# Four GNN layers on one core: setup on two queues, 512-column sums, roots moved off GpSimd

### What is the reference?

```python
# layer 0: edge softmax of q[dst].k[src], 8 heads, + h @ Wres.T
# layer 1: out = segment_sum((h @ W)[src] * (edge_attr_16 @ edge_w), dst) + b
# layer 2: layernorm, attention, max-pooled gate, then
h2 = h_att @ W_hr + b_hr + h_skip
h2 = _layer_norm(h2, ln2_g, ln2_b)
out = elu(h2 @ W_si + b_si) + h2
# layer 3: graph convolution with self loops
deg = segment_sum(ones, col); dinv = where(deg > 0, rsqrt(deg), 0.0)
norm = dinv[row] * dinv[col]
out = relu(segment_sum((x @ W)[row] * norm, col) + b)
```

### What was edited?

Setup: the weights go out on ScalarE's queue, the edge loads come first on SyncE's; only what hangs on the inverse root waits for it; the root of the counts is made by ScalarE and VectorE; the bias parts are formed after the counts. l0m: the block's input is added by TensorE with two 512-column products of the identity, and ScalarE copies the sum out. Both `y_rows` (l1n and l2n) and `y_and_z` (l2b) add their rows with 512-column products in the place of one 128-column product for each tile. l1n: all roots move to ScalarE and VectorE, and the gain goes to GpSimd. The tables `AT` of l0m, l1n, l2n and l2b are new.

```diff
@@ setup
+                sp.wait_ge(filled, 4)
+                for dst, src in target_list:
+                    sp.dma_start(dst, src).then_inc(edges_in, 16)
+                for dst, src in source_list:
+                    sp.dma_start(dst, src).then_inc(src_in, 16)
...
-                for k in range(5):
+                for k in (0, 1, 2, 4, 3):
+                    if k == 3:
+                        sp.wait_ge(dinv_ready, 1)
...
+            @block.scalar
+            def _(act):
+                    for dst, src in loads:
+                        act.dma_start(dst, src).then_inc(loaded, 16)
+                act.preload_act_table_set("natural_log_exp_and_others")
+                act.wait_ge(parts_ready, 1)
+                for k, dst in enumerate((bias3, biassi, biashr, bias1)):
+                    for j in range(3):
+                        act.dma_start(dst[j:j + 1, :], part[:, k, j, :]).then_inc(spread, 16)
+                act.wait_ge(count_ready, 1)
+                act.activation(count_log[:, :], count[:, :], ACT.Ln).then_inc(guessed, 1)
+                act.wait_ge(guessed, 1)
+                act.activation(guess[:, :], count_log[:, :], ACT.Exp, scale=-0.5).then_inc(guessed, 1)
+                act.wait_ge(guessed, 2)
+                act.activation(guess2[:, :], guess[:, :], ACT.Square).then_inc(guessed, 1)
...
-                g.wait_ge(count_ready, 1)
-                g.tensor_tensor(tabs[:, 3, :], count[:, :], halfl[:, :], ALU.pow).then_inc(dinv_ready, 1)
...
@@ NodeNorms, l0m (sum_on_pe)
+                    def copy_x2(i, h):
+                        act.wait_ge(self.mm_ready, i * U + h + 1)
+                        wait(act, self.x2_stored[h], 16 * i)
+                        wait(act, self.var_ready[1], (i - 1) * U + h + 1)
+                        act.activation(flat(self.x2[h]), bk(0, 2), ACT.Identity).then_inc(self.x2_ready, 1)
...
+                    if self.sum_on_pe:
+                        for b in range(2):
+                            ins = pe.matmul(bk(b), ident[:, :], flat(self.x0[h])[:, 512 * b:512 * b + 512], start=False,
+                                            stop=True)
...
@@ NodeOuts, l1n (roots_on_act, gain_on_pool) and l2n
+                if self.roots_on_act:
+                    for k, n in ((0, "O_GUESSH"), (1, "O_GUESS3")):
+                        steps[n] = lambda i, h, k=k: rough_root(
+                            act, self.root_link[k], i * U + h + 1, self.small[k][h], self.var_ready[k], self.guessed[k])
...
+                    for b in range(2):
+                        pe.matmul(bk(self.by + b), ident[:, :], flat(self.x2[h])[:, 512 * b:512 * b + 512], start=True,
+                                  stop=False)
                     for t in range(W):
-                        pe.matmul(btile(self.by + t // 4, t % 4), self.hTh[h % 2][:, t, :], ident[:, :], start=True,
-                                  stop=False)
-                        ins = pe.matmul(btile(self.by + t // 4, t % 4), ident[:, :], self.x2[h][:, t, :], start=False,
-                                        stop=True)
+                        ins = pe.matmul(btile(self.by + t // 4, t % 4), self.hTh[h % 2][:, t, :], ident[:, :],
+                                        start=False, stop=t % 4 == 3)
...
-            outs = NodeOuts("l1n", phase, ctx, 0, groups, (0, 2, 4), False)
+            outs = NodeOuts("l1n", phase, ctx, 0, groups, (0, 2, 4), True)
...
-                    "ROOT": lambda i, h: inverse_root(g, root_link, i * U + h + 1, small[h], EW, var_ready, rstd_ready),
...
+                    "GUESS": lambda i, h: rough_root(act, root_link, i * U + h + 1, small[h], var_ready, guessed),
+                    "GUESS2": lambda i, h: rough_root(act, root2_link, i * U + h + 1, small2[h], var2_ready, guessed2)}
```

More of the change, by code:

```diff
@@ L218, in bass_gnn @@
             one = sb("one", [P, L], F32, ctx)
-            halfl = sb("halfl", [P, L], F32, ctx)
+            count_log = sb("count_log", [P, L], F32, ctx)
+            guess = sb("guess", [P, L], F32, ctx)
+            guess2 = sb("guess2", [P, L], F32, ctx)
             count = sb("count", [P, L], F32, ctx)
@@ L258, in bass_gnn, with source_loads, target_loads @@
             nload = len(loads)
[L260 to L265, removed]
+            def source_loads():
+                yield ints[0:FULL, 3, :], a["src"][0:FULL * L].rearrange("(p l) -> p l", l=L)
+                if REST:
+                    yield ints[FULL:FULL + 1, 3, 0:REST], a["src"][FULL * L:E].rearrange("(o l) -> o l", o=1)
+            def target_loads():
+                d = a["dst"]
+                yield ints[0:FULL, 0, :], d[0:FULL * L].rearrange("(p l) -> p l", l=L)
+                if REST:
+                    yield ints[FULL:FULL + 1, 0, 0:REST], d[FULL * L:E].rearrange("(o l) -> o l", o=1)
                 yield ints[0:1, 1, 1:L], d[0:L - 1].rearrange("(o l) -> o l", o=1)
@@ L285, in _ @@
                              ).then_inc(attr_in, 16)
[L286 to L295, removed]
                 sp.wait_ge(count_ready, 1)
-                sp.wait_ge(dinv_ready, 1)
                 for k in range(2):
                     sp.dma_start(masks[k].rearrange("(p l) -> p l", p=P), mask2[:, k, :]).then_inc(tabled, 16)
-                for k in range(5):
+                for k in (0, 1, 2, 4, 3):
+                    if k == 3:
+                        sp.wait_ge(dinv_ready, 1)
                     sp.dma_start(lin[k].rearrange("(p l) -> p l", p=P), tabs[:, k, :]).then_inc(tabled, 16)
@@ L309, in _ @@
                 sp.wait_ge(attr_in, 32)
-                sp.wait_ge(spread, 16 * 12)
                 sp.wait_ge(reloaded, 16 * 10)
                 sp.wait_ge(map_set, 16)
+            @block.scalar
+            def _(act):
+                with nc.allow_non_contiguous_dma(reason="a few columns of weights' length"):
+                    for dst, src in loads:
[11 more added lines that the diff above has]
+                act.activation(guess2[:, :], guess[:, :], ACT.Square).then_inc(guessed, 1)
+                act.wait_ge(spread, 16 * 12)
             @block.gpsimd
@@ L335, in in_head @@
                                     channel_multiplier=sign * mult).then_inc(pool_ok, 1)
[L337 to L341 removed]
+                in_head(heads, (-DH, 0, 1), 1, 4)
+                in_head(heads, (-DH, 0, 1), -1, 5)
             @block.tensor
             def _(pe):
[L345 removed]
+                pe.wait_ge(pool_ok, 6)
                 pe.wait_ge(loaded, 16 * nload)
@@ L373, in _ @@
             def _(v):
-                ch = Chain(v, link, 45)
+                ch = Chain(v, link, 46)
                 v.memset(blank[:, :], 0.0).then_inc(blanked, 1)
@@ L404, in _ @@
                               ).then_inc(gates_copied, 1)
[L405 to L414, removed]
                 ch.mark(v.scalar_tensor_tensor(out=tabs[:, 2, :], in0=more[:, :], scalar=BIG, in1=val[:, 0, :],
                                                op0=ALU.mult, op1=ALU.add))
-                ch.mark(v.tensor_copy(tabs[:, 0, :], val[:, 3, :]))
+                v.wait_ge(src_in, 16 * len(source_list))
+                ch.mark(v.tensor_copy(tabs[:, 0, :], ints[:, 3, :]))
                 ch.mark(v.tensor_copy(tabs[:, 1, :], val[:, 0, :]))
@@ L439, in _ @@
                 v.sem_inc(count_ready, 1)
+                ch.mark(v.tensor_copy(left[:, 0, :], rows[:, 0, :]))
+                ch.mark(v.tensor_copy(left[:, 2:4, :], rows[:, 2:4, :]))
+                ch.link(v.tensor_scalar(left[:, 1, :], rows[:, 1, :], 1.0, None, ALU.add))
+                for j in range(3):
+                    for k in range(4):
+                        ins = v.tensor_copy(part[:, :, j, k * C:(k + 1) * C], left[:, :, :])
+                    ch.link(ins)
+                    if j < 2:
+                        ch.link(v.tensor_tensor(left[:, :, :], left[:, :, :], part[:, :, j, 0:C], ALU.subtract))
+                v.sem_inc(parts_ready, 1)
+                v.wait_ge(guessed, 3)
+                ch.link(v.scalar_tensor_tensor(out=guess2[:, :], in0=guess2[:, :], scalar=-0.5, in1=count[:, :],
+                                               op0=ALU.mult, op1=ALU.mult))
+                v.scalar_tensor_tensor(out=tabs[:, 3, :], in0=guess2[:, :], scalar=1.5, in1=guess[:, :], op0=ALU.add,
+                                       op1=ALU.mult).then_inc(dinv_ready, 1)
                 v.tensor_copy(wqkv[:, :, :], ps[0][:, 0:3 * C].rearrange("p (k c) -> p k c", k=3))
@@ L632, in bass_gnn, with __init__ @@
         class NodeNorms:
-            def __init__(self, name, phase, ctx, first, count, on_pool):
+            def __init__(self, name, phase, ctx, first, count, on_pool, sum_on_pe=False):
                 def sem(n):
@@ L644, in ring @@
                     return [sb(f"{name}_{n}{k}", list(shape), F32, ctx) for k in range(depth)]
-                self.first, self.count, self.on_pool = first, count, on_pool
```

(61 more changed lines are left out.)

34 lines of the change are left out of this document (15 added, 19 removed).

### What did one profiled run look like?

The page is one execution under the profiler, slowest core; times in us unless marked ns, Lnnn a source line. Parts: engine busy times, 40 slices in busy tenths (PEclk is TensorE's granted clock), DMA queues, the critical chain, the costliest instruction groups (busy, mean ns, idle before and its releaser), DMA issues. The chain is left out here.

```text
span 4303.5 us, 64746 instructions
## 1 busy us (share of the span) xinstructions
PE 2995.2 (70%) x17243; PEld 2209.5 (51%) x17243; DVE 3077.6 (72%) x7282; ACT 2511.4 (58%) x5597; POOL 2805.7 (65%) x2808
## 2 busy tenths in 40 slices
PE   0777773365666588888888699999992778643333
PEld 0444441244555466666666466666661667533332
DVE  2899996788999688888888466666665777643333
ACT  0788984366666576676676476777761677510000
POOL 3777772577774466666666688888870333377777
PEclk9999997677777789889889899999995899855555
DMA  1677775688777455555555466666653778643332
GB/s 61 202 245 243 246 242 159 181 227 237 255 259 248 145 182 190 176 179 189 178 177 170 155 203 207 200 202 207 201 193 101 238 247 250 207 126 118 118 113 84
DMA packets 588190, 813.53 MB, mean 189 GB/s; under 512 B 94679, under 2 KB 375368, under 8 KB 588040
## 3 DMA queue, kind: packets, MB, share of 16 engines
q1 hardware_dynamic: 531624, 723.54, 51.7%
q0 software_dynamic: 56448, 88.63, 7.9%
HBM read 459.67 MB, written 355.45 MB: 189 GB/s over the span
## 5 line engine op out<-in xcount | busy, mean ns | idle before, releaser
L553 POOL DMA_INDIRECT l_xin<-t_n,l_index x588 | 661.4, 1125 | 197.3 <-issue 165.5
L553 POOL DMA_INDIRECT l_xin<-in_x_dram,l_index x392 | 449.9, 1148 | 141.6 <-issue 121.3
L553 POOL DMA_INDIRECT l_xin<-t_x,l_index x196 | 230.3, 1175 | 206.8 <-DVE l_index L546 144.0
L509 POOL TENSOR_TENSOR l2b_small<-l2b_small,half 128x4 f32<-128x4 f32 x98 | 116.5, 1189 | 337.6 <-DVE l2b_small L2071 337.6
L2173 ACT ACTIVATE l_hT<-ps 128x1024 f32<-128x1024 f32 x49 | 50.2, 1024 | 484.3 <-PE ps L2188 484.3
L1416 POOL DMA_INDIRECT row_map<-edge_row,scat_i x196 | 205.0, 1046 | 170.0 <-POOLq L81 106.7
L1421 POOL DMA_INDIRECT smap_i<-row_map,src_i x196 | 232.1, 1184 | 72.3 <-issue 65.6
L559 POOL DMA_INDIRECT out_dram<-l_res,l_index x196 | 205.2, 1047 | 65.3 <-issue 56.1
L2194 PE MATMUL ps<-w,l_total 128*128 128x128 f32 x392 | 101.7, 441 | 162.5 <-DVE l_total L2216 162.5
L2187 PE MATMUL ps<-ident,l_xin 128*128 128x128 f32 x196 | 84.6, 432 | 185.7 <-DMA l_xin<-t_n,l_index 185.7
L2212 DVE TENSOR_TENSOR_SCAN l_agg<-l_same,l_agg,l_hT 128x512 f32<-128x512 f32 x48 | 61.6, 1284 | 195.0 <-ACT l_hT L2173 195.0
(11 more groups left out here) (365 smaller groups left out, 10970.6 us busy)
## 6 DMA issues: line engine op xcount, KB each, us to landing
l0n_x<-in_x_dram SPq DMA_DIRECT2D x49, 512.0 KB, 4.9
hd_e<-l_hT SPq DMA_DIRECT2D x98, 256.0 KB, 2.1
t_x<-l0n_x SPq DMA_DIRECT2D x49, 512.0 KB, 5.5
t_n<-l0n_n SPq DMA_DIRECT2D x49, 512.0 KB
l0m_x<-in_x_dram SPq DMA_DIRECT2D x49, 512.0 KB, 7.5
t_x<-l0m_x SPq DMA_DIRECT2D x49, 512.0 KB, 6.9
t_n<-l0m_n SPq DMA_DIRECT2D x49, 512.0 KB
l1n_n<-t_n SPq DMA_DIRECT2D x49, 512.0 KB, 5.9
```

What stands on the lines that cost most here:

```text
L509: g.tensor_tensor(sm[:, RSTD, t], sm[:, VAR, t], half[:, t], ALU.pow).then_inc(link, 1)
L553: g.indirect_dma_start(out=dst[:, w, :], out_offset=None, in_=table, in_offset=bass.IndirectOffsetOnAxis(ap=index[:, w:w + 1], axis=0), bo ...
```

### How long did it take before?

| | us |
|---|---|
| median of 3 runs | 4304.88 (4302.82 to 4316.41) |
| the profiled execution | 4305.28, span 4303.5 |
| granted TensorE clock, mean | 0.834 |
| busy PE / PEld / DVE / ACT / POOL | 2995.2 / 2209.5 / 3077.6 / 2511.4 / 2805.7 |
| node sum of l0m on DVE (L792 l0m_x) | 59.7, 1218 ns each, x49 |
| gain of l1n on DVE (L953 l1n_u) | 59.8, 1220 ns each, x49 |
| powers on POOL, l1n_small (L509) | 186.1, 1899 ns each, x98 |
| powers on POOL, l_smallb / l_small (L509) | 77.0 / 49.3, 1571 / 1006 ns each, x49 |
| guess of one root on ACT (L607, L609, L611), in l0n | from 104.57 to 105.26 |
| its refinement on DVE (L616, L619, L622) | from 105.29 to 105.86 |

### What did the forecast say?

Each phase was given its own bound: GpSimd's power in the setup, VectorE in l0m, nothing saturated in l1n, TensorE in l2n, transfers in l2b. Savings 39 + 35 + 55 + 5 + 5 = 139 us gave 4166 us, range 4110 to 4225.

### Did it help?

Change in run time: -2.2%.

The kernel after the change took 4209.44 us (median of 4 runs, 4201.54 to 4221.77), beside 4305.26 us for the kernel before in the same rounds: a ratio of 0.9775, 95% interval 0.9757 to 0.9792. The profiled execution has a span of 4199.9 us, 103.6 less than before. The forecast was 4166 us, range 4110 to 4225: right in direction and within its range, 43 us too optimistic on the time, and partly for wrong reasons.

The account below looks back on a forecast made before the run.

Parts of the forecast that it names:

- Setup: Setup: counts near 31 us instead of 52, inverse root near 46 instead of 84, the end 39 us earlier.
- l0m: l0m: VectorE is the bound; the node sum of 1.22 us a block leaves, 60 us in 49 blocks, 35 counted.
- l1n: l1n: saturated nowhere; powers leave GpSimd, and with a new order 19.1 us a group becomes near 18: 55 us.
- l2n: l2n: TensorE alone is the bound, 780 of 780 us; 512-column products save almost nothing: 5 us.
- l2b: l2b: the phase moves by its transfers, 5 us saved.
- The strongest way to the other side: l1n: ScalarE and VectorE block each other, 21.5 us a group; with l0m's longer chain, 4350 us; chance of slower 0.03.

### Why was the prediction right, and where it was right by luck?

**The main cause.** The kernel is 103.6 us shorter in the profile because l0m lost 59.9 us, the setup 42.0 and l1n 29.9, while l2n and l2b gave back 26.1. The largest part, l0m's, comes from taking the node sum off VectorE together with an order of issue made for it: with the sum moved and the old order the phase took 654.0 us (655.8 with the copy in another slot), with the new order and the old sum 713.3, with neither 644.3, with both 584.4. VectorE was busy 90% of the phase where neither or both were changed and 81% where one was, where it stood 72.5 us for a root that ScalarE issued late, or 87.6 us for TensorE's product. The setup's part is a power of 31.74 us on GpSimd that became 1.9 us on two engines, and counts that were ready at 29.3 us instead of 52; l1n's is some 72 us that the new order brought, less 45 to 51 that the gain's move to GpSimd cost.

**Setup: right.** The forecast was 39 us from the power's removal and the earlier counts, and 42.0 came. It placed the counts near 31 and the root near 46; they stood near 29.3 and 45.6. With the power back on GpSimd and the new queues the setup took 72.6 us, with the root moved and one queue 69.5: 26 and 30 us alone, 42 together. The missing 14 us are the 14.4 us that the root waits in ScalarE's queue behind the twelve bias stores; with the root moved and one queue it started 0.4 us after the counts.

**l0m: right that VectorE is the bound, wrong size.** VectorE was busy 335 of 350 us late in the phase, and the sum's 60 us left it; the forecast counted only 35 of them, for two reasons. The first part of the phase was taken for held back by its transfers. That step failed: before the change a window of it ran at a DMA share of 0.83 and 226 GB/s, and after the change one ran at 0.94 and 266 GB/s. And GpSimd's indirect transfers were said to end only some 50 us before the phase. They were issued until 1355 us, and the phase ended at 1425.7 and not near 1407 as its description has it, so there were 71 us of room; after the change 23 us are left. The step also gave the new order table no price: it treated the 1.22 us a block as a gain that any order would return. Measured, the old order returned none of it.

**l1n: right in sign, wrong in reason.** The forecast was 55 us, from 19.1 to 18 us a group, for powers moved off GpSimd together with a new order, and it counted four roots a group moved. That was a misreading of the change, which its description repeats ("all roots move"): the last argument in l1n's call turns on the gain's move, and the two roots of the node blocks stay as powers (1752 ns each after the change); only the two roots of the edge groups move. The base was too long as well: before the change l1n's final sums came every 18.4 us (883.9 us for 48), and the forecast 18 would have been worth some 20 us, not 55; after the change they came every 17.8 us. The reason fell too. With those roots back and the gain back on VectorE, so that the new order and wide sums alone remained, l1n took 890.5 us against 963.8 before; the wide sums without the new order gave 962.9. So the order is worth some 72 us. What the old order cost can be read in the waits of VectorE, which is idle 199 us of the phase before the change and 128 with the new order alone: 82.5 us for the gathered rows and 83.1 for TensorE's last product became 10.6 and 12.9. The move of the edge roots brought 2 to 7 us on top of the order with the gain on VectorE, which is within the spread between kernels, and 20 with the gain on GpSimd. Then the gain's move took 45 to 51 us back, with the edge roots moved: VectorE was rid of 60 us of work and got 77 us of delay from GpSimd's 2.4 us instructions, and it stood idle 28 us more. The prediction booked the gain as 1.22 us a group saved. An order worth 72 us that was not priced apart and a loss of 45 or more that was booked as a gain nearly cancelled; that the phase came within 25 us of the forecast is luck.

**l2n: the wide products priced right, the order not at all.** The forecast took a 512-column product for hardly cheaper than four of 128 columns (0.86 against 0.9 us) and counted 5 us. That held: the row sum of a block took 3.69 us from its start to the next product after the change and 3.77 before, and with the old order l2n took 868.4, 859.8 and 859.7 us with wide sums, and 867.1 with narrow ones. But the phase grew by 19.3 us, and the new order alone, with narrow sums, gives 884.8. TensorE filled all of its time in the inner part before; the new order added 13 us of idle time over the whole phase (32.0 to 44.6), 12 of them in the inner 750, most of it before transposes that come right behind those of the other rows. The profile names no releaser for most of these waits. The other 7 us are busy time, which the new order also raises with narrow sums (835.1 to 842.5); why stays open.

**l2b: too small to settle.** The forecast of -5 met +6.8. Same code gave 447.5 and 456.1, and the old order with wide sums gave 427.5, 426.3 and 441.6, beside 440.7 before. Order alone 461.8. The old order looks better by some 20 us (the means with wide sums are 432 and 452, single pairs 6 to 30 apart); how much the wide sums bring stays open.

**The strongest way to the other side,** l1n growing to 21.5 us a group by blocking of ScalarE and VectorE and eating the setup's gain, did not come; the interval of l1n's final sum was 17.8 us (853.1 us for 48). But mixed parts can lose: the new orders with the old operations in l0m, l2n and l2b made the kernel 1.9% slower in spite of a setup shorter by 29.5 us.

**What stays open:** within an order table many starts changed at once, TensorE's, ScalarE's, VectorE's and the transfers'. Which of them carries l1n's 72 us was not tried. Nor is it shown how much of l0m's 713.3 us, with the new order and the sum still on VectorE, comes from TensorE's lower clock there (0.67, beside 0.77 before and 0.84 after).

### What carries over to other kernels?

Where every engine issues in a fixed order, the order has a price of its own: give it a term in the sum, and measure old and new operations each with the old and the new order. The corners came out differently here. In l0m neither part paid without the other; in l1n the new order paid 72 us without the moves; in l2n, where TensorE was busy 100% of the inner phase, the new order only cost. A kernel with setup and l0m as changed, l1n in the new order with the old places of its roots and gain, and the old orders in l2n and l2b ran in 4096.59 us, 113 us below the change as made. Before moving elementwise work from VectorE to GpSimd, ask what VectorE does meanwhile: here 60 us taken off came back as 77 us of delay.

### What did the runs show of the hardware that was not expected?

- A VectorE instruction of 128x4 elements took 1.79 us instead of 0.17 beside a 2.35 us GpSimd instruction over 128x1024; on average over 49 of them 950 ns against 172. In l1n after the change 25 of the 49 were caught, and each ended 0.02 to 0.03 us after GpSimd's instruction. VectorE instructions that read one input from PSUM kept their length in the same phase (1215 and 1217 ns on average, beside 1217 and 1217 with the gain on VectorE). The delay runs the other way as well: GpSimd's scaling of one 128x128 tile took 450 ns on average before the change and 893 after; beside VectorE's scan one took 1.42 us. That belongs to the order and not to the gain: with the new order alone the average was 1098 ns.
- The power on GpSimd: 31.74 us for 128x196 elements, 1.0 to 1.9 us on average for 4 or 8 a partition; logarithm, exponential, square and the two VectorE steps took 1.9 us for the same 128x196.
- Float32 products at full clock, from start to start: 0.22 us for 128 columns even with new weights each time, 0.86 to 0.96 us for 512. The weight loads (0.19 us each) hid behind the columns: TensorE was busy 780 of 780 us with 524 us of loads beside it, so there was nothing for the wide form to save.
